# Half-size slots among the second layer's expert slots

## What was changed

The number of slots is still 39, but 7 of them become half slots of 128 rows, which have buffers, semaphores and code of their own. The later slots are 26 full ones (6 to 31) and 7 half ones. The plan now rounds each expert's remaining rows up to 128 rows, and splits the count in pairs of 128 (a full slot) and at most one odd 128 (a half slot). Pairs that don't fit in 26 full slots go to two half slots each. The sorted list of pairs is cut in two: even full slots take pairs 0 to 12, odd full slots pairs 13 to 25.

Four full slots and one half slot make a group (`body(j)`): group j has the full slots a = 4j+6 to a+3, and the half slot stands between a+2 and a+3. There are six groups, the first written out, five in the hardware loop, and behind them the last two full slots with the seventh half slot (`last`).

A half slot on PE is 2 transposes, 12 up matmuls of 512 columns in which the rows are stationary and the weights move, 4 transposes of the hidden values (`half_turn`), and 12 down matmuls of 256 columns. Its weights are loaded whole each time, in four pieces of 0.5 MB and one W2 of 0.5 MB, without a condition.

The diff, cut to its core:

```diff
+NF, NH = 2 * TOK // T1, E - 1
+NT1 = NF + NH
...
+                e.iota(num_i[:, 0:N2], pattern=[[1, N2 // 2], [N2 // 2, 2]], base=0, channel_multiplier=0).then_inc(s_num, 1)
...
-    EARLY_TABLE, PLAN_STEPS, PLAN_CONSTANTS = 14, 18, 6 + 2 * TC
+    EARLY_TABLE, PLAN_SLOTS, PLAN_STEPS, PLAN_CONSTANTS = 14, 20, 33, 9 + 2 * TC
...
+        def body(j):                         # SP
+            a = group(j)
+            e = entry(q, 1, NF + j, E - 1)
+            if is_int(j):
+                half_piece(q, j, e, 0)
+            load(q, a + 1, 1)
+            half_x(q, j)
+            half_piece(q, j, e, 1)
+            load(q, a + 2, 0)
+            half_piece(q, j, e, 2)
+            load(q, a + 3, 1)
+            half_piece(q, j, e, 3)
+            half_w2(q, j, e)
+            load(q, a + 4, 0)
+            half_piece(q, j + 1, entry(q, 1, NF + j + 1, E - 1), 0)
...
-    def up(q, i, par, m):
+    def up(q, i, par, m, half=None):
+        if half is not None and m == 0:
+            q.wait_ge(sh_hf, half + 1)
+        if half is not None and m == 2:
+            q.wait_ge(sh_hlo, half + 1)
...
+    def half_up(q, j):
+        q.wait_ge(sh_xTlo, j + 1)
+        for v in range(2):
+            q.wait_ge(sh_w[v], 32 * (j + 1))
+            q.wait_ge(s_hf, front(j) * FC + v + 1)
+            k = 0
+            for c in range(KC):
+                for w, x in ((0, hxT_hi), (0, hxT_lo), (1, hxT_hi)):
+                    mm = q.matmul(ps[:, UP_BANK + v, :], x[:, c, :], hup[:, v, w, c, :],
+                                  start=(k == 0), stop=(k == 3 * KC - 1))
+                    k += 1
+            mm.then_inc(sh_up, 1)
...
+    def half_turn(q, j):
+        q.wait_ge(sh_hf, j + 1)
+        q.wait_ge(s_hf, front(j) * FC + 3)
+        for m in range(FC):
+            mm = q.transpose(ps[:, UP_BANK + 2, m * P:(m + 1) * P], hhf[:, m * P:(m + 1) * P], p.ident[:, :])
+        mm.then_inc(sh_hT, 1)
...
+    def half_piece(q, j, e, c):
+        h, w = c // 2, c % 2
+        wait(q, sh_up, 2 * j)
+        land(q, j)
+        q.dma_start(hup[:, h, w, :, :].rearrange("p c f -> p (c f)").bitcast(F32), p.up1[e, :, h, w, :]).then_inc(sh_w[h], 16)
...
+        def body(j):                         # PE
+            a = group(j)
+            ups(a, 0)
+            transposes(q, a + 1, 1)
+            down(q, a - 1, 1, half=None if is_int(j) else j - 1)
+            ups(a + 1, 1)
+            transposes(q, a + 2, 0)
+            down(q, a, 0)
+            ups(a + 2, 0)
+            half_transposes(q, j)
+            down(q, a + 1, 1)
+            half_up(q, j)
+            transposes(q, a + 3, 1)
+            down(q, a + 2, 0)
+            half_turn(q, j)
+            ups(a + 3, 1, j)
+            transposes(q, a + 4, 0)
+            half_down(q, j)
...
+        def last(a):                         # PE
+            j = NH - 1
+            ups(a, 0)
+            half_transposes(q, j)
+            down(q, a - 1, 1, half=j - 1)
+            half_up(q, j)
+            transposes(q, a + 1, 1)
+            down(q, a, 0)
+            half_turn(q, j)
+            ups(a + 1, 1, j)
+            half_down(q, j)
+            down(q, a + 1, 1, half=j)
...
+        def half(j):                         # ACT
+            q.wait_ge(sh_up, 2 * j + 1)
+            wait(q, sh_hf, j)
+            q.activation(hsg[:, :], ps[:, UP_BANK, :], ACT.Silu).then_inc(sh_sg, 1)
+            q.wait_ge(sh_w2, 16 * (j + 1))
+            wait(q, sh_dn, j)
+            q.activation(hw2_hi[:, :, :], hw2[:, :, :], ACT.Copy).then_inc(sh_w2hi, 1)
+            s_split_x(q, front(j) + 1)
+            q.wait_ge(sh_hT, j + 1)
+            q.activation(hT_hi[:, :, :].rearrange("p m t -> p (m t)"), ps[:, UP_BANK + 2, :], ACT.Copy).then_inc(sh_hhi, 1)
...
+        def body(j):                         # POOL
+            a = group(j)
+            add(q, a - 1, 1, None if is_int(j) else j - 1)
+            add(q, a, 0)
+            add(q, a + 1, 1)
+            add(q, a + 2, 0)
+            half_add(q, j)
```

More of the change, by code:

```diff
@@ L1454, in nth, with group, front, slots @@
         return (i + 2) // 2 if is_int(i) else (i + 2) >> 1
-    def tiles_loop(eng, body, done):
-        for i in range(done, EARLY):
-            body(i, i % 2, False)
-        with eng.Fori(EARLY // 2, NT1 // 2) as j:
-            body(2 * j, 0, False)
-            body(2 * j + 1, 1, False)
-        body(NT1 - 1, 0, True)
-    assert NT1 % 2 == 1 and EARLY % 2 == 0
+    def group(j):
+        return 4 * j + EARLY
+    def front(j):
+        return group(j) + (0 if is_int(j) and j == NH - 1 else 2)
+    def slots(eng, body, last):
+        body(0)
+        with eng.Fori(1, NH - 1) as j:
+            body(j)
+        last(group(NH - 1))
+    assert NF == group(NH - 1) + 2 and EARLY % 2 == 0
     def land(eng, i):
@@ L1726, in scalar, with full @@
     def scalar(q):
-        def body(i, par, last):
+        def full(i, par, half=None, last=False):
             for m in range(FC):
@@ L1733, in body @@
                     hidden_hi(q, i, par, m - 1)
-            if not last:
+            if half is not None:
+                q.wait_ge(sh_xT, half + 1)
+                q.activation(hxT_hi[:, :, :].rearrange("p c t -> p (c t)"), ps[:, HX_BANK, 0:D], ACT.Copy).then_inc(sh_xThi, 1)
+            elif not last:
                 s_split_x(q, i + 1)
@@ new lines, in vector, with body, last, half_add @@
+        for i in range(2, EARLY):
+            full(i, i % 2)
+        rest(rows_from.PLAN_STEPS)
+        def body(j):
+            a = group(j)
+            full(a, 0)
+            full(a + 1, 1)
+            full(a + 2, 0, half=j)
+            half(j)
+            full(a + 3, 1, behind=j)
+        def last(a):
+            full(a, 0, half=NH - 1)
+            half(NH - 1)
+            full(a + 1, 1, behind=NH - 1, last=True)
+            outputs(q, a + 1, 1)
+        slots(q, body, last)
+    def half_add(q, j):
+        q.wait_ge(s_add, 16 * TC * (front(j) + 1))
+        q.wait_ge(sh_y, j + 1)
+        land(q, j)
+        q.indirect_dma_start(p.out[:, :], bass.IndirectOffsetOnAxis(ap=hdest[:, :], axis=0),
+                             hy[:, :], None, compute_op=ALU.add).then_inc(sh_add, 16)
@@ L1852, in add @@
+    def add(q, i, par, half=None):
         wait(q, s_add, 16 * TC * i)
+        if half is not None:
+            q.wait_ge(sh_add, 16 * (half + 1))
         for c in range(TC):
```

277 lines of the change are left out of this document (204 added, 73 removed).

## What the kernel has to compute

```python
gate_scores = jax.nn.softmax(x @ Wg, axis=-1)
topk_scores, topk_idx = jax.lax.top_k(gate_scores, 2)
topk_scores = topk_scores / (topk_scores.sum(-1, keepdims=True) + 1e-08)
gate = jnp.einsum('bsh,ehi->bsei', x, W11)        # 8 experts, 256 -> 512
value = jnp.einsum('bsh,ehi->bsei', x, W12)
fused = gate * jax.nn.sigmoid(gate) * value
expert_out = jnp.einsum('bsei,eih->bseh', fused, W2)   # 512 -> 256
out = jnp.sum(topk_scores[..., None] * gathered, axis=2)   # the two chosen experts
```

## Baseline

| | us |
|---|---|
| median of the three timed runs | 1092.3 |
| the profiled execution | 1094.86 |
| its span, first to last instruction | 1093.1 |
| PE busy | 1036.2 (95%) |
| DVE, ACT, POOL busy | 727.9, 674.7, 526.2 |

### Profiler output for the unedited kernel

How to read it: one execution, slowest core, us unless ns; L and a number is a source line. 1 busy time by engine, 2 the same in 40 slices (tenths; PEclk the granted TensorE clock), 3 DMA queues, 4 the chain that set the end, 5 groups by cost and what they waited for, 6 DMA issues and landing times.

```text
span 1093.1 us, 25342 instructions
## 1 busy us (share of the span) xinstructions
PE 1036.2 (95%) x7872; PEld 966.8 (88%) x7872; DVE 727.9 (67%) x2246; ACT 674.7 (62%) x2488; POOL 526.2 (48%) x527
## 2 busy tenths in 40 slices
PE   6999999799999999889999999997999999999994
PEld 4688888599999999667999999896999999999994
DVE  6778886545444544567677778777677777777773
ACT  2788887445554553459999999864355554454551
POOL 1346766533332224316568887665434333334433
PEclk9999999899999999999999999999999999999998
DMA  9920000566666676400112221358897866498532
GB/s 317 338 84 20 31 31 30 198 238 226 219 217 225 217 252 218 140 15 30 40 50 74 74 74 65 122 173 264 235 326 216 285 150 176 82 361 263 107 63 29
DMA packets 94362, 171.45 MB, mean 157 GB/s; under 512 B 12099, under 2 KB 71877, under 8 KB 91845
## 3 DMA queue, kind: packets, MB, share of 16 engines
q1 hardware_dynamic: 76900, 143.26, 38.0%
q0 software_dynamic: 17376, 27.15, 11.7%
HBM read 151.60 MB, written 63.34 MB: 197 GB/s over the span
## 4 chain that ended last, share of the span: by engine, by line
PE 82%; DVE 8%; ACT 3%; issue 2%; POOL 2%; DMA 1%; another core or an unknown queue 1%; SPq 0%; DVEq 0%; POOLq 0%; ACTq 0%
PE psum L1613 18%; PE psum L712 11%; PE psum L732 11%; PE psum L1267 10%; PE psum L1284 10%; PE psum L1627 9%; PE psum L684 3%; ACT L_prob L787 2%; PE psum L738 2%; PE psum L391 1%; PE psum L1594 1%; DVE L_m_lo L443 1%; PE psum L699 1%; PE psum L354 1%; PE psum L693 1%
## 5 line engine op out<-in xcount | busy, mean ns | idle before, releaser
L787 ACT ACTIVATE L_prob<-psum,L_neg_max 128x64 f32<-128x64 f32 x768 | 229.3, 364 | 4.8 <-DVE L_neg_max L1084 4.7
L1613 PE MATMUL psum<-E_xT_hi,E_up_w 128*128 128x256 f32 x1248 | 224.4, 279 | 4.2 <-DVE E_xT_lo L1759 2.8
L1856 POOL DMA_INDIRECT out<-E_y,E_dest x78 | 127.9, 1639 | 201.4 <-DMA out<-E_y,E_dest 111.2
L1613 PEld LDWEIGHTS psum<-E_xT_hi,E_up_w 128*128 128x128 f32 x1248 | 193.0, 189 | 5.2 <-DVE E_xT_lo L1759 3.2
L787 ACT ACTIVATION_READ_ACCUMULATOR L_prob<-psum,L_neg_max 128x1 f32 x768 | 196.3, 258 | 0.0
L1613 PE MATMUL psum<-E_xT_lo,E_up_w 128*128 128x256 f32 x624 | 173.6, 278 | 0.4 <-issue 0.4
L1695 ACT ACTIVATE E_sg<-psum 128x256 f32<-128x256 f32 x156 | 59.3, 383 | 148.5 <-PE psum L1613 145.9
L1613 PEld LDWEIGHTS psum<-E_xT_lo,E_up_w 128*128 128x128 f32 x624 | 117.9, 189 | 1.2 <-issue 1.2
L825 POOL TENSOR_TENSOR L_prob<-L_prob,L_rcp 128x512 f32<-128x512 f32 (+1 forms) x64 | 94.3, 1474 | 41.9 <-DVE L_rcp L1048 40.4
L732 PE MATMUL psum<-L_n_hi,L_pT_hi 128*128 128x256 f32 x384 | 107.4, 280 | 3.4 <-DVE L_pT_lo L1091 3.4
L1325 ACT ACTIVATE E_h_hi<-psum 128x256 fp32r<-128x256 f32 (+1 forms) x128 | 55.7, 437 | 85.8 <-PE psum L1267 85.8
(11 more groups left out here) (227 smaller groups left out, 3063.7 us busy)
## 6 DMA issues: line engine op xcount, KB each, us to landing
E_up_w<-up SPq DMA_DIRECT2D x33, 2048.0 KB
E_w<-in_w SPq DMA_DIRECT2D x36, 512.0 KB
E_w<-in_w SPq DMA_DIRECT2D x16, 1024.0 KB, 7.2
E_xin<-rows SPq DMA_DIRECT2D x39, 260.0 KB
E_raw<-in_w SPq DMA_DIRECT2D x16, 512.0 KB, 6.6
up<-E_raw_hi SPq DMA_DIRECT2D x16, 512.0 KB, 6.0
up<-E_raw_lo SPq DMA_DIRECT2D x16, 512.0 KB, 3.8
E_up_w<-up SPq DMA_DIRECT2D x12, 512.0 KB
```

The source lines that it names most:

```text
L787: last = e.activation(prob[q][:, h * KEYS:(h + 1) * KEYS], scores_ps(t)[:, h * KEYS:(h + 1) * KEYS], ACT.Exp, bias=nmx[:, q, h, :], accum_ ...
L1613: mm = q.matmul(bank, up_w[wpar(i, par)][:, half, w, c, m * P:(m + 1) * P], x[:, c, :], start=(k == 0), stop=(k == 3 * KC - 1))
L1856: q.indirect_dma_start(p.out[:, :], bass.IndirectOffsetOnAxis(ap=dest[:, par, c, :], axis=0), y[:, par, c, :], None, compute_op=ALU.add).t ...
```

## A guess before measuring

PE, busy 95% of the span, was taken to bound the kernel. Terms -26.6 + 2.4 + 5.5 + 0.8 + 1.5 - 1.9 = -18.3 us, from 1092.3, gave 1074 us; 8-in-10 range 1063 to 1086.

## Measured

Run time went down by 1.3%.

The kernel after took 1078.57 us (median of four runs, 1071.07 to 1079.43), the kernel before 1091.07 us on the same chip. The ratio is 0.9867, 95% interval 0.9835 to 0.9898: 11 to 18 us less, clear of no change. The profiled executions are of 1094.86 us (span 1093.1) and 1078.21 us (span 1076.3).

What follows compares the result with a forecast made beforehand.

Steps and rivals of the forecast that it cites:

- PE's work: On PE, seven full slots become half ones: 60.3 us off, 33.7 us on, net 26.6 us less.
- Short cover: At a group's end, 12 down matmuls, not 24, cover DVE's row split: 0.4 us in six groups, 2.4 us more.
- DMA waits: PE waits for weights at slot 7, slots 19 and 20, and the sixth half slot: 5.5 us more together.
- The plan and new code: 33 plan steps instead of 18 on DVE, 0.8 us more; code written out or first run, 1.5 us more.
- The end: At the kernel's end, the last adds start 1.9 us sooner, with the half slot's single add in between.
- The group without loads: In the loop of later slots, a group where nothing is loaded takes 39.3 to 39.8 us.
- all hidden: Rival: waits for DMA and new code are nothing; 26.7 us less, 1065.6 us; chance 0.22.
- Code fetch: Rival: three more halts of 4.32 us for code instead of 1.5 us; 1085.5 us; chance 0.10.
- POOL's adds: Rival: POOL's adds set the pace in two groups with traffic, 4 us more each; 1082 us; chance 0.10.
- The slower rival: Each half slot waits 3.1 us for its weights and loses 1.7 us to PE's clock: 33.6 us, 1102 us; chance 0.06.

Runs made afterwards that it cites:

- e4: Kernel before with one of two down products moved ahead of the transposes in odd slots, shortening the row split's cover; 1099.56 us, ratio 1.0082.
- e5: Kernel before with four slots, not two, written out per turn of the later loop, same work and order; 1088.37 us, ratio 0.9992.
- e8: Kernel after without its seven half slots on any engine and without their loads and adds; 1033.45 us, ratio 0.9486 to before.
- e14: Kernel after with two row buffers, weight pieces issued in order of need, and the half slot's turn between slot a+2's down products; 1070.46 us, ratio 0.9816.
- e2: Kernel after with weight pieces of half slots 2 to 7 cut to 256 bytes per partition; 1073.05 us, ratio 0.9837 to before.
- e6: Kernel after with each half slot's first up-weight piece issued behind slot a+1's loads, not ahead; 1074.42 us, ratio 0.9877 to before.
- e10: Kernel after with slot a+2's second down product moved behind slot a+4's transposes, its scaling on DVE in slot a+3; 1097.48 us, ratio 1.0065 to before.
- e1: Kernel after with full slots given the pairs in plain sorted order, not one half each for even and odd slots; 1102.74 us, ratio 1.0125 to before.
- e9: Kernel after with each half slot's 12 down matmuls done twice; 1076.85 us, ratio 0.9876 to before.
- e12: Kernel after with a second pair of row buffers, so slot a+4's row split runs ahead of slot a+3's last up part; 1076.36 us, ratio 0.985 to before.

## Afterwards

### Why the prediction was right

It was right in sign and range, with the mechanism that was forecast, and the sum is off by parts that partly cancel, which is luck. Between the two profiled executions the span falls by 16.8 us, forecast 18.3:

- **PE's work.** Forecast -26.6 us. Measured -26.4. The half slot is 0.14 + 2.80 + 0.35 + 1.46 = 4.75 us from start to start (rows' transposes, up, turn, down), and 0.1 for the up matmul behind the turn, as forecast.
- **Short cover.** Forecast 0.4 us in six groups. Measured 0.49 in five and 0.32 in one, 2.8 us.
- **DMA waits.** Forecast 5.5 us more. Measured 5.7 against 0.8 before, 4.9 more. Slot 7 and the sixth half slot are right (1.5 for 1, 0.9 for 1.5), but the 3 us put down to slots 19 and 20 came as 1.6, 0.4 and, not foreseen, 1.2 at slot 23. The place is slot a+1 behind a half slot: PE has 1.4 us less to do between issue and need. (A piece of 0.5 MB alone, which the prediction's estimate puts at 3.2 us, took 6.1 from issue to landing, the median of 28, in a queue that is full of other loads.)
- **The plan and new code.** Forecast 0.8 and 1.5 us more. Neither can be seen. Slot 6 starts 2.8 us earlier after, but that is no effect of the change: in three kernels with before's plan (before, e4, e5) it starts at 789.5, 783.0 and 781.4 us, in eleven with after's at 780.8 to 788.1, mean 783.6. With that spread a cost of the plan of 1 or 2 us is not excluded. Of new code the later part of after shows no halt: each of its waits is one of those listed here.
- **The end.** Forecast 1.9 us less, measured 0.9. A new wait of 1.3 us stands ahead of it, PE for DVE's half output at 1059.87, before the last down product can take its bank; I had not counted it.
- **The step that was missing.** The group without loads was forecast at 39.3 to 39.8 us and takes 40.9, since I priced all matmuls by the fast rows. Rows of 5.67 and 5.92 us stood among them, and I took them for noise. Counted over all later slots the slow pace costs 4.4 us more than before. e8 shows that it goes with the half slots, e14 that their turn starts it for 36 matmuls, e4 that a wait is followed by it; e5 speaks against the loop's length.

Sum: -26.4 + 2.8 + 4.9 + 4.4 + 1.3 - 0.9 - 2.8 = -16.7 us, each part good to some 0.2 us. Without the 2.8 us of the unchanged part it is -13.9; the medians give -12.5, and the ratio's interval 11 to 18 us. Against -18.3 that is 4.4 us short, as much as the slow pace, which the forecast lacked; that the other misses (DMA, plan, code, the end) add up to nothing is chance.

The rivals: all hidden fell by after's own waits for weights, which e2 and e6 change with the pieces. Code fetch fell by after's rows and e5, which show no halt of 4 us in the later slots. POOL's adds did not set the pace in after: its PE never waited for DVE longer than 1.0 us, and that was for a product. In e10, where they come 8 us later, they did. The slower rival is what e1 shows, waits and clock: with the pairs in sorted order the half slots lose 28.0 us (21.3 in their up series, 6.7 ahead of them) where the rival had 33.6.

Open is what makes the pace. What the rows of all 14 traces from 782 us on say is when it comes. Behind a wait of PE 78 of 89 up series are slow (after has a fast one, at 953.04), behind the turn's 4 transposes 58 of 64; 61 of 70 runs of down matmuls behind the half slot's own 2 transposes are slow too. Without a wait, behind down matmuls at the fast pace, 153 up series are fast and 18 slow, and in exactly these 18 the second matmul came 0.122 us or more behind the first, in the others 0.115 to 0.120. Whether that first delay makes the pace or belongs to it, no row shows. A full slot's 4 transposes ahead of down matmuls never started the slow pace (107 of 107) and ended it in 59 of 117. That fits e9, where the wait goes and transposes ahead of 24 down matmuls end what the turn began, and e12, where the short delay stays. A run in which the low part ends 1 us ahead, without more work on PE, would settle it and was not made.

### What to carry to other kernels

Leaving out work of an engine that is 95% busy gave back only 14 of 26.4 us here. Look first at what the pieces that are cut were covering: 7.7 us went for lost cover (the row split 2.8, the weights' lead 4.9), and 4.4 for a slower pace of the matmuls that stay. Where a transfer takes longer than a slot, the order in which the slots meet their experts can be worth more than the work saved: here 28 us against 13. And before an output step is moved later, read how long the adds behind it wait for each other; they had no slack, and neither did the end.

### What the runs showed of the hardware

Matmuls of 256 columns run at two paces at one granted clock of 1.00: 0.1135 or 0.1178 us each (48 in 5.44 or 5.66). All 15 of e4's waits of 0.48 us were followed by the slower. A wait of 2.1 us in e9 and one of 3.8 us in e1 were followed by a granted clock of 0.72 and 0.50 over the next 5 us, one of 2.4 us in e6 (ahead of 927.18) by 1.00; of two waits of 2.8 us one was followed by matmuls at the lower clock (e12), the other not (e1). At 0.50 a matmul of 512 columns took 0.43 us from start to start, at 1.00 0.23. A kernel with 9.6 us more matmuls (e9) was no slower for it.
